# Third layer's experts: each expert's kept tokens, listed by one-hot products, gathered and scattered

**Profiler page.** The page is one execution under the profiler, slowest core; times in us unless marked ns, Lnnn a source line. Parts: engine busy times, 40 slices in busy tenths (PEclk is TensorE's granted clock), DMA queues, the critical chain, the costliest instruction groups (busy, mean ns, idle before and its releaser), DMA issues. The chain is left out here.

```text
span 4681.0 us, 89198 instructions
## 1 busy us (share of the span) xinstructions
PE 3667.7 (78%) x31748; PEld 2349.1 (50%) x31748; DVE 2884.9 (62%) x7864; ACT 2111.5 (45%) x4664; POOL 1132.7 (24%) x2231
## 2 busy tenths in 40 slices
PE   5886988877886758468999898669957978859982
PEld 2433554544553458424444443244525765658982
DVE  4874664447884745436777775477755577865453
ACT  2664665223334435325666664445621124425651
POOL 2321221021111334500111100253200032133555
PEclk9987999888996879768999998689977999979996
DMA  4323230032213312121111210423300040022322
GB/s 95 49 36 56 53 57 23 20 89 39 35 21 44 74 52 76 51 29 33 32 30 29 36 26 16 59 36 57 44 11 5 8 117 18 12 86 79 96 82 65
DMA packets 298900, 219.50 MB, mean 47 GB/s; under 512 B 44515, under 2 KB 283712, under 8 KB 298284
## 3 DMA queue, kind: packets, MB, share of 16 engines
q1 hardware_dynamic: 286172, 188.60, 20.6%
q0 software_dynamic: 12288, 25.19, 1.8%
HBM read 63.31 MB, written 48.58 MB: 24 GB/s over the span
## 5 line engine op out<-in xcount | busy, mean ns | idle before, releaser
L1316 ACT ACTIVATE PT<-ps 128x512 f32<-128x512 f32 (+1 forms) x1600 | 811.9, 559 | 519.7 <-PE ps L1376 274.8
L1266 DVE TENSOR_REDUCE M<-ps 128x2 f32<-128x512 f32 x1024 | 655.4, 684 | 288.1 <-PE ps L1250 259.3
L1229 PE MATMUL ps<-SKB 49*128 49x256 bf16 (+2 forms) x3584 | 434.7, 280 | 169.8 <-DMA SKB<-HH 71.2
L1263 DVE TENSOR_REDUCE M<-ps 128x3 f32<-128x384 f32 x768 | 390.5, 550 | 187.3 <-PE ps L1247 124.5
L1411 PE MATMUL ps<-PT,VA 128*9 128x256 f32 (+1 forms) x7168 | 455.9, 374 | 1.4 <-ACT PT L1316 1.0
L1356 PE MATMUL ps<-SKB 51*128 51x256 bf16 (+2 forms) x3584 | 367.6, 272 | 87.8 <-DMA SKB<-MT 69.8
L3337 ACT ACTIVATE SKB<-ps,SKB 128x128 f32<-128x128 f32 x1032 | 295.5, 372 | 283.2 <-PE ps L3257 212.5
L1229 PEld LDWEIGHTS ps<-SKB 48*128 48x128 bf16 (+1 forms) x3584 | 138.5, 95 | 472.3 <-issue 157.4
L3399 DVE COPY SKB<-SKB 128x1028 f32 (+1 forms) x258 | 185.6, 719 | 292.3 <-PE ps L3266 161.8
L3266 PE MATMUL ps<-SKB 128*128 128x128 f32 x2064 | 287.2, 284 | 33.9 <-ACT SKB L3337 25.9
L425 POOL TENSOR_TENSOR NW<-NW 128x4 f32<-128x4 f32 x336 | 70.2, 209 | 970.6 <-DVE NW L418 942.3
(11 more groups left out here) (441 smaller groups left out, 7071.4 us busy)
## 6 DMA issues: line engine op xcount, KB each, us to landing
SKB<-HH SPq DMA_DIRECT2D x1224, 64.0 KB
SKB<-HH SPq DMA_DIRECT2D x576, 32.0 KB
PT<-L_sorted_rows SPq DMA_DIRECT2D x258, 64.0 KB
L_sorted_results<-SKB SPq DMA_DIRECT2D x258, 64.0 KB
SKB<-in_L3f_w SPq DMA_DIRECT2D x32, 256.0 KB
L_sorted_rows<-TV SPq DMA_DIRECT2D x2, 4032.0 KB, 28.5
SKB<-scratch SPq DMA_DIRECT2D x2, 2048.0 KB, 11.1
SKB<-in_L1f_w SPq DMA_DIRECT2D x16, 256.0 KB
```

Source lines behind the costliest of these rows:

```text
L1229: k = e.matmul(self.mx_bank(m + i)[:, o:o + n], K.QS[self.set(c)][64 * i:64 * i + rows, s, 256 * bb + 128 * qt:256 * bb + 128 * qt + 128], ...
L1263: k = e.tensor_reduce(K.M3[n % 2][:, hh, 0:3], mx[:, 0:384].rearrange("p (a k) -> p a k", a=3), axis=AX.X, op=ALU.max)
L1266: k = e.tensor_reduce(K.M3[n % 2][:, hh, 0:2], mx.rearrange("p (a k) -> p a k", a=2), axis=AX.X, op=ALU.max)
L1316: e.activation(K.PT[:, x % 4, n * i:n * i + n], self.st_bank(x, i)[:, 0:n], ACT.Exp, bias=0.0, scale=self.scale).then_inc(*self.exp.inc())
```

**Old kernel.**

| what | value |
|---|---|
| median of 3 runs | 4690.95 us (4669.28 to 4691.98) |
| profiled execution, its own time | 4682.76 us |
| profiled execution, span of the trace | 4681.0 us |
| TensorE busy | 3667.7 us (78%) |
| VectorE busy | 2884.9 us (62%) |
| ScalarE busy | 2111.5 us (45%) |
| GpSimd busy | 1132.7 us (24%) |
| DMA, written and read | 219.50 MB, mean 47 GB/s |

**Computes.**

```python
B, S, D = (2, 256, 128); FFN = 256; E = 8; TOP_K = 2; CAP_FACTOR = 1.25
CAP = max(math.ceil(B * S * TOP_K * CAP_FACTOR / E), 1)   # 160
def _moe(x, w_router, w1, w2):
    xf = x.reshape(t, d)
    probs = jax.nn.softmax(xf @ w_router, axis=-1)
    g, eidx = jax.lax.top_k(probs, TOP_K)
    fg, fe = g.reshape(t * TOP_K), eidx.reshape(t * TOP_K)
    tok_of = jnp.arange(t * TOP_K) // TOP_K
    masked = jnp.where(fe[None, :] == jnp.arange(E)[:, None], fg[None, :], -jnp.inf)
    vals, idx = jax.lax.top_k(masked, CAP)
    gates = jnp.where(jnp.isfinite(vals), vals, 0.0)
    tok = tok_of[idx]
    h = jax.nn.relu(jnp.einsum('ecd,edf->ecf', xf[tok], w1))
    ye = jnp.einsum('ecf,efd->ecd', h, w2) * gates[..., None]
    return jnp.zeros_like(xf).at[tok.reshape(-1)].add(ye.reshape(-1, d)).reshape(b, s, d)
```

**Change tried.**

`Experts` of the third layer becomes `CappedExperts`. The attention stage before also stores its RMS-scaled rows, untransposed, to DRAM (`XS`). `Capacity` no longer multiplies the gates but leaves a mask of kept pairs. From it the position of each pair in its expert's list is counted by a scan and a product with a triangular matrix; the position is split in two digits, each digit becomes a one-hot table, and 32 products of 128 by 80 give the lists: ten columns of 128 row numbers, 160 places for each of 8 experts. Ten indirect transfers gather the rows, TensorE turns them, each expert multiplies its 160 columns in two halves of 80, and the results, turned back, are scattered by ten indirect transfers to a place per token and choice in DRAM (`YS`, zeroed beforehand). All 8192 places are then read back, 512 KB a chunk, multiplied by their gates, and added to `X`, followed by the tail as before. The weights of all eight experts are loaded at once instead of one by one in three buffers.

```diff
         if c > 0:
             e.wait_ge(*self.turned.at(c - 1))
+            if self.rows_out:
+                e.wait_ge(*self.rows_out.at(c - 1))
...
+        c = self.out_at.get(g - 10)
+        if c is not None and self.rows_to:
+            self.rows_to.sp_rows(e, c)
...
+        po, row = self.K.po, self.row
         self.prev.done(e)
+        for k, dst in enumerate((row, self.row1)):
+            e.tensor_tensor(dst, self.prev.OH[k].rearrange("p t e -> p e t"),
+                            self.tokens[k].rearrange("p (o t) -> p o t", o=1).to_broadcast([128, 8, 32]), ALU.mult
+                            ).then_inc(*po.inc())
+        e.wait_ge(*po.now())
+        e.tensor_tensor(row, row, self.row1, ALU.add).then_inc(*self.rowed.inc())
 
...
-        e.tensor_tensor(cmp_, cmp_, r3, ALU.add).then_inc(*dv.inc())
-        e.wait_ge(*dv.now())
-        e.tensor_tensor(gv, gv, cmp_, ALU.mult).then_inc(*self.capped.inc())
+        e.tensor_tensor(cmp_, cmp_, r3, ALU.add).then_inc(*self.capped.inc())
         e.wait_ge(*self.capped.at(0))
...
+class CappedExperts:
...
+        self.YY = [(big if c < 6 else sk)[:, 1024 * (c % 6):1024 * (c % 6) + 1024].rearrange("p (t k d) -> p t k d", t=4, k=2)
+                   for c in range(8)]
...
+        self.HB = big[:, 0:4096].rearrange("p (t e b) -> p t e b", t=32, e=8)
+        self.HA = big[:, 4096:6656].rearrange("p (t e a) -> p t e a", t=32, e=8)
+        self.pos, self.b, self.a, self.scan = (big[:, 7168 + 256 * i:7424 + 256 * i] for i in range(4))
...
+        self.XS = nc.dram_tensor("L2_rows", (4096, 128), F32).ap()
+        self.YS = nc.dram_tensor("L2_results", (8192 + 1280, 128), F32).ap()
...
+    def sp_rows(self, e, c):
+        e.wait_ge(*self.ahead.tail.scaled.at(c))
+        e.dma_start(self.XS[512 * c:512 * c + 512, :].rearrange("(t p) d -> p t d", p=128), self.K.RR[1][:, :, :]
+                    ).then_inc(*self.ahead.tail.rows_out.inc(c))
+    def sp(self, e):
+        K = self.K
+        for x in range(8):
+            e.dma_start(self.WT[x][:, 0:256], K.A["L2f_w1"][x]).then_inc(self.loaded.sem, 16)
+            e.dma_start(self.WT[x][:, 256:512], K.A["L2f_w2"][x]).then_inc(self.loaded.sem, 16)
+        e.wait_ge(*self.zero.at(0))
+        z = self.zeros.rearrange("p (o k) -> p o k", o=1).to_broadcast([128, 64, 128])
+        e.dma_start(self.YS[0:8192, :].rearrange("(a p) k -> p a k", p=128), z).then_inc(self.zeroed.sem, 16)
+        e.wait_ge(*self.scattered.at(0))
+        y = self.YS[0:8192, :].rearrange("(t p k) d -> p t k d", p=128, k=2)
+        for c in range(8):
+            e.dma_start(self.YY[c], y[:, 4 * c:4 * c + 4, :, :]).then_inc(*self.landed.inc(c))
+    def one_hot(self, e, out, digit, iota, first):
+        sh = [128, 16, 8, iota.shape[1]]
+        return e.tensor_tensor(out[:, first:first + 16, :, :],
+                               digit.rearrange("p (e t o) -> p t e o", e=8, o=1)[:, first:first + 16, :, :].to_broadcast(sh),
+                               iota.rearrange("p (t e n) -> p t e n", t=1, e=1).to_broadcast(sh), ALU.is_equal)
+    def pool(self, e):
+        K = self.K
+        self.prev.done(e)
+        for h in range(2):
+            e.wait_ge(*self.is_a.at(h))
+            ha = self.HA[:, 16 * h:16 * h + 16, :, :]
+            row = self.prev.row.rearrange("p e (t o) -> p t e o", o=1)[:, 16 * h:16 * h + 16, :, :].to_broadcast([128, 16, 8, 10])
+            e.tensor_tensor(ha, ha, row, ALU.mult).then_inc(*self.hot_a.inc())
+        e.wait_ge(*self.ahead.tail.rows_out.at(7))
+        e.wait_ge(*self.idx.at(0))
+        for a in range(10):
+            if a >= 4:
+                e.wait_ge(*self.gathered.at(a - 4))
+            e.indirect_dma_start(self.XG[a], None, self.XS, bass.IndirectOffsetOnAxis(ap=self.src.bitcast(I32)[:, a:a + 1], axis=0)
+                                 ).then_inc(*self.gathered.inc(a))
+        e.wait_ge(*self.idx.at(1))
+        e.wait_ge(*self.zeroed.at(0))
+        for a in range(10):
+            e.wait_ge(*self.yr.at(a))
+            e.indirect_dma_start(self.YS, bass.IndirectOffsetOnAxis(ap=self.dst.bitcast(I32)[:, a:a + 1], axis=0), self.YR[a], None
+                                 ).then_inc(self.scattered.sem, 16)
+        for c in range(8):
+            e.wait_ge(*self.gated.at(c))
+            e.tensor_tensor(K.xc(c), K.xc(c), self.ZZ[c % 2].rearrange("p (a b) -> p a b", a=4), ALU.add).then_inc(*self.added.inc())
+            if c > 0:
+                self.tail.pool_root(e, c - 1)
+        self.tail.pool_root(e, 7)
+    def pe(self, e):
+        K, W = self.K, self.W
+        self.prev.done(e)
+        e.wait_ge(*self.scanned.at(0))
+        e.matmul(K.PS[:, 3, 0:8], W["triu"], self.scan.rearrange("p (e t) -> p e t", e=8)[:, :, 31], start=True, stop=True
+                 ).then_inc(*self.based.inc())
+        for t in range(32):
+            if t % 16 == 0:
+                e.wait_ge(*self.hot_a.at(t // 16))
+                e.wait_ge(*self.hot_b.at(t // 16))
+            k = e.matmul(K.PS[:, 4, 0:80], self.HB[:, t, :, :].rearrange("p e b -> p (e b)"),
+                         self.HA[:, t, :, :].rearrange("p e a -> p (e a)"), start=t == 0, stop=t == 31)
+        k.then_inc(*self.listed.inc())
+        e.wait_ge(*self.loaded.at(0))
+        self.pe_rows(e, 0)
+        self.pe_experts(e, 0)
+        self.pe_rows(e, 1)
+        self.pe_results(e, 0)
+        self.pe_experts(e, 1)
+        self.pe_results(e, 1)
+        for c in range(8):
+            self.tail.pe_turn(e, c)
+    def pe_experts(self, e, h):
+        K = self.K
+        e.wait_ge(*self.xe.at(5 * h + 4))
+        for x in range(9):
+            u = 8 * h + x
+            if x < 8:
+                if u >= 2:
+                    e.wait_ge(*self.hidden.at(u - 2))
+                for hc in range(2):
+                    k = e.matmul(K.PS[:, 4 + u % 2, 80 * hc:80 * hc + 80], self.WT[x][:, 128 * hc:128 * hc + 128],
+                                 self.XE[h][:, 80 * x:80 * x + 80], start=True, stop=True)
+                k.then_inc(*self.up.inc())
+            if x > 0:
+                x, u = x - 1, u - 1
+                e.wait_ge(*self.hidden.at(u))
+                if h == 1 and x % 4 == 0:
+                    e.wait_ge(*self.yt.at(x // 4))
+                for hc in range(2):
+                    k = e.matmul(K.PS[:, 6 + x // 4, 80 * (x % 4):80 * (x % 4) + 80], self.WT[x][:, 256 + 128 * hc:384 + 128 * hc],
+                                 self.HX[:, u, 80 * hc:80 * hc + 80], start=hc == 0, stop=hc == 1)
+                if x % 4 == 3:
+                    k.then_inc(*self.dn.inc())
...
+    def act(self, e):
+        self.prev.done(e)
+        self.act_rows(e, 0)
+        self.act_turned(e, 0)
+        self.act_rows(e, 1)
+        self.act_results(e, 0)
+        self.act_turned(e, 1)
+        self.act_results(e, 1)
+        for c in range(8):
+            if c >= 2:
+                e.wait_ge(*self.added.at(c - 2))
+            e.wait_ge(*self.landed.at(c))
+            for i in range(4):
+                k = e.activation(self.ZZ[c % 2][:, 128 * i:128 * i + 128], self.YY[c][:, i, 1, :], ACT.Copy, bias=0.0,
+                                 scale=self.GK[:, 32 + 4 * c + i:33 + 4 * c + i])
+            k.then_inc(*self.gated.inc())
+            if c >= 3:
+                self.tail.act_turn(e, c - 3)
+        for c in range(5, 8):
+            self.tail.act_turn(e, c)
...
+    def dve_lists(self, e):
+        K, C, dv = self.K, self.prev, self.K.dv
+        zero = K.PT[:, 1, 768:800]
+        scan = self.scan.rearrange("p (e t) -> p e t", e=8)
+        for x in range(8):
+            k = e.tensor_tensor_scan(scan[:, x, :], C.keep[:, x, :], zero, 0.0, ALU.add, ALU.add)
+        k.then_inc(*self.scanned.inc())
+        e.wait_ge(*C.rowed.at(0))
+        e.tensor_tensor(C.row, C.row, C.keep, ALU.mult).then_inc(*dv.inc())
+        e.wait_ge(*self.scanned.at(0))
+        e.wait_ge(*self.based.at(0))
+        e.scalar_tensor_tensor(out=self.pos.rearrange("p (e t) -> p e t", e=8), in0=scan, scalar=8388607.0,
+                               in1=K.PS[:, 3, 0:8].rearrange("p (e o) -> p e o", o=1).to_broadcast([128, 8, 32]),
+                               op0=ALU.add, op1=ALU.add).then_inc(*dv.inc())
+        e.wait_ge(*dv.now())
+        up = 0x4B000000
+        e.tensor_scalar(self.a.bitcast(I32), self.pos.bitcast(I32), 240, up, ALU.bitwise_and, ALU.bitwise_or).then_inc(*dv.inc())
+        e.tensor_scalar(self.b.bitcast(I32), self.pos.bitcast(I32), 15, up, ALU.bitwise_and, ALU.bitwise_or).then_inc(*dv.inc())
+        e.wait_ge(*dv.now())
+        for h in range(2):
+            self.one_hot(e, self.HA, self.a, self.ita, 16 * h).then_inc(*self.is_a.inc())
+        for h in range(2):
+            self.one_hot(e, self.HB, self.b, self.itb, 16 * h).then_inc(*self.hot_b.inc())
+        e.wait_ge(*self.listed.at(0))
+        prod = self.prod.rearrange("p (e a) -> p e a", e=8)
```

(182 more changed lines are left out.)

**Forecast.** The prediction took TensorE's dense matmuls to set a 246 us stage; the new chain's terms summed to about 142 us, saving 104 us, with storing rows put at 4 us. It predicted 4590 us, in 4550 to 4625 us.

**Effect.** The edit saved 2.5% of the run time.

| what | before | after |
|---|---|---|
| median of 8 runs | 4682.81 us | 4564.64 us (4556.15 to 4572.01) |
| ratio, 95% interval | | 0.9749 (0.9730 to 0.9768) |
| profiled execution, its own time | 4682.76 us | 4576.52 us |
| profiled execution, span | 4681.0 us | 4574.7 us |
| TensorE busy | 3667.7 us | 3500.6 us |

The kernel is faster by 118 us (109 to 126 us, by the interval of the ratio). The profiled execution of after is one of the longer ones, so the two spans differ by 106 us only; in it the new stage begins 12.6 us later than the old one, of which 8.7 us were there before the stage that stores the rows began (first projection at 3098.4 against 3089.7 us).

A forecast was written before the change was run, and what follows sets the result against it.

The forecast's parts named there:

- That the change replaces this stage and little else: The capacity search before stays as it is, so only the 246 us of the dense experts are replaced.
- Storing the rows: In the stage before, storing the rows was put at 4 us.
- The capacity search: Just before the dense experts' stage; it was to stay as it is.
- Zeroing: Zeroing, like loading weights, was to fit under the capacity search.
- lists, to the first gather: Start of the new stage: one-hot tables at most 15 us; with scan, masks, 32 small matmuls and index arithmetic 26 us.
- first five gathers, to the first product: Five of ten gathers needed before the experts begin, GpSimd held about 1.0 us each: about 9 us with landing.
- experts, to the last five scatters: 16 units of 160 columns, each a chain across two engines at 2.2 us; with turns and copies 46 us.
- those scatters, to the read-back's issue: After the experts, the last five scatters and their landing: 9 us.
- first chunk read back: After the last scatters land, 4 us until the first results are read back.
- tail: Stage's end, now standing alone: GpSimd's addition and root, about 5 us a chunk, eight times, and 8 us to drain: 48 us.
- stage: From the capacity search's last step to the next layer's first matmul: about 142 us instead of 246, saving 104 us.
- The way to a slower kernel: All 20 indirect transfers on the path until landed, some 7 us each: stage near 264 us, kernel near 4709; slower 0.02.

**Why the prediction was right, and where its sum was off.**

The main cause of the gain is the TensorE work that is gone. The dense experts sent all 4096 tokens through all eight experts, 64 units of one expert and 512 tokens, and TensorE set each. With two experts only, so with 16 of those units, and nothing else changed, the stage fell from 247.4 to 77.7 us, 3.54 us a unit, and the kernel to 4509 us. The changed kernel, which multiplies only the kept tokens, has 16 units of one expert and 80 tokens; its stage takes 127.5 us and the kernel 4565 us. So about 170 us were to be had from the units, and 50 us of them are given back.

That the change replaces this stage and little else: right. Its stage is shorter by 119.9 us, and the medians differ by 118 us. Storing the rows, put at 4 us, lengthened the attention stage from its first projection to the first router product from 362.7 to 365.3 us in the one pair of traces; that was not tested alone. The capacity search, which was to stay as it is, took 1.3 us more in the same traces (98.8 to 100.1 us from the first router product to its last step). Zeroing landed 16.5 us after its issue at 3474.2 us, long before the first scatter at 3616.9 us: it fitted under the capacity search, as forecast.

The sum, term by term, in us:

| term | forecast | measured |
|---|---|---|
| lists, to the first gather | 26 | 26.6 |
| first five gathers, to the first product | 9 | 8.8 |
| experts, to the last five scatters | 46 | 33.4 |
| those scatters, to the read-back's issue | 9 | 7.4 |
| first chunk read back | 4 | 3.9 |
| tail | 48 | 47.4 |
| stage | 142 | 127.5 |

The term that was off in size is the experts': 46 us were forecast, 16 units at 2.2 us as a chain across two engines and 10.8 us of turns and copies around them. It took 33.4 us, some 7.9 us less in the units and 4.7 us less around them. The unit took 1.71 us and is no such chain: TensorE's first products show 0.5 us of idle time in all, its second none, so it does not wait for the ReLU. (The forecast's 160 columns a unit are twice 80: each product of a unit has 80.) Its eight instructions, each with a weight load of 128 columns, follow each other every 0.213 us, and that is the whole unit. With half the columns in every product the unit stayed at 1.71 us and the stage at 127.7 us; with half the weight loads, and so half the instructions, it fell to 0.85 us and the stage to 115.5 us. Whether the load itself sets the 0.213 us or a price that each instruction pays whatever its size, no run separates. The experts' term holds 12.6 of the 14.5 us by which the stage was forecast too long; the units alone hold more than half of it. TensorE ran at the 1.2 GHz level there; in the dense stage with 16 units, at a granted clock of 1.00, 16 instructions of 128 columns with loads of the same shape took 1.95 us, 0.12 us each. The Trainium skill (TensorE: Matmul & The Clock Gate, section LDWEIGHTS) says that a load's time goes with the number of weight columns; no run here changed that number. An estimate by that section's formula of the Trainium skill is 107 ns for 128 columns, half of the 213 ns from one instruction to the next here, with 32-bit operands at the 1.2 GHz level.

The lists came out at the forecast length partly by luck. Of the 26 us, at most 15 were for VectorE's one-hot tables and the other 11 for the scan, the masks, the small products and the index arithmetic. The tables took 11.8 us, and the products alone 13.9 us: 64 instructions at 0.217 us, nearly the experts' spacing. They began 4.3 us before the tables were done, which made up for part of that.

The way to a slower kernel, all twenty indirect transfers on the path at some 7 us each, did not come about, and no row of the kernel before gave that price. Made to wait for each other, the transfers came mostly every 2.7 to 3.0 us, and the stage grew by only 13.1 us, because ten of the twenty ran while TensorE multiplied the other half of the tokens. Issued freely they came every 1.27 us. The Trainium skill (DMA: Bandwidth & Descriptors, section Anatomy of one DMA — SWDGE (gpsimd) path) gives a transfer that GpSimd issues a fixed cost of about 2.0 us beside its bytes, mostly until its landing is confirmed; it does not speak of indirect ones there. For these 64 KB that is an estimate of 2.15 us by the Trainium skill, somewhat under the 2.7 to 3.0 us of the runs.

The tail was sized well, at 5.0 us a chunk; GpSimd's addition in it, put at about 1.2 us with rows that show none, measured 1.27 us. That GpSimd alone sets it is only argued: VectorE was busy 37.7 of those 47 us and GpSimd 31.0, each slows the other at times (a root operation of 0.20 us took GpSimd 1.18 us at 3661.21 us, beside a VectorE pass over a chunk), and no run took one of them away.

**What to carry to other kernels.**

When dense masked work is replaced by lists, price the work that goes by its units and the new chain by its joints: here 48 units of 3.54 us went, and lists, transfers and a tail with nothing left to hide under came back at 50 us net. For batches of 80 columns an expert's price here was its loads with their instructions: half the columns saved nothing, half the loads 12.0 us. Indirect transfers issued ahead of their use cost the path one landing and the issue of a few, not the sum of all landings: five gathers 8.8 us and the last five scatters 7.4 us here, while the other ten ran under the products.

**What the runs showed of the hardware.**

TensorE stayed at a granted clock of 0.50 through the whole new stage, 3564 to 3691 us, even where the experts' products kept it busy 13.76 of 14 us and the lists' products 13.91 of 15 us; in the dense stage it had 0.50 from 3552 to 3558 us, busy 5.69 of 6 us, and 0.99 from there to 3790 us. A TensorE that looks full in the busy column can therefore sit at the lower level, and the list and expert products here were paid at it.

While GpSimd added a chunk of 512 columns (1.26 us), a VectorE operation of 4 elements a partition took 1.13 us (3658.77 and 3658.93 us in the timeline of the changed kernel) that takes 0.17 us elsewhere (3653.39 us), and ended with the addition. So GpSimd's addition was not wholly off VectorE's time.
